# An attention step with q and k projected in two parts, the row maxima side by side, and VectorE's memory-only operations behind the others

## The chip, the core and the metric

The program runs on one core of a Trainium2 chip. Five engines work beside each other and meet at semaphores: TensorE (matmuls, PE in the profile, its weight loads PEld), VectorE (DVE), ScalarE (ACT), GpSimd (POOL) and SyncE, which issues DMAs (SP). The metric is the device time of one execution in microseconds. The kernel before has a median of 442.56 us over three runs (441.95 to 442.85).

## The reference

Three stages on x of shape (16, 2, 4096), float32. The tokeniser is a convolution and a projection, folded into one matmul here, and gives h of shape (16, 128, 256): 16 batches of 128 rows of 256. Then attention with a residual, then a mixture of experts with a residual. The attention, which the change touches:

```python
h = h + _L0_attn_ref(_layernorm(h, axis=-1), ...)
# inside, with 16 heads of 16:
q_lat = (x @ Wq_down).reshape(b, t, H, L)        # k_lat and v_lat likewise
q_c = einsum('bthl,ld->bhtd', q_lat, Wq_up_c)    # q_e, k_c, k_e and v likewise
q = concatenate([q_c, _apply_rope(q_e, cos, sin)], axis=-1)   # k likewise
scores = einsum('bhqd,bhkd->bhqk', q, k) * scale # the mask's sides follow
att = softmax(where(causal, scores, -inf), axis=-1)
y = einsum('bhqk,bhkd->bhqd', att, v)            # then y @ Wc
```

Each head reads 8 columns unrotated and 8 rotated. The experts route 512 tokens each to 8 experts and add the gated outputs to h.

## The kernel before, in words

Each engine has its own instruction list, written out by hand in the order in which it is to run; an instruction waits at semaphores, and what stands behind it on its engine waits with it. Nothing else sets the order.

The down and up projections of q, k and v are multiplied into one matrix `wqkv` in the beginning. Precise operands are held as two float16 parts, a high one and a low one (the rest), and a product is made of three terms: high by high, high by low, low by high. So `project` makes six matmuls (three terms, two halves of the 256 rows of the contraction): the first four read the high part of xT, the last two its low part.

The attention runs in 16 steps, one per batch b, b = 0 to 15; steps 3 to 10 are in a hardware loop of four steps a turn, the others are written out. Three batches are in work at once. Within step b:

- batch b+3: VectorE normalises it (`norm1`, L790, into `xhat`), TensorE transposes xhat (`xhat_t`, L490, into the PSUM bank `front`), ScalarE copies it to float16 (`high_xT`), and in the following step VectorE makes the low part (`low_xT`, L787).
- batch b+2: TensorE projects q and k (`qk`, L500, into the bank `qk_ps`), ScalarE saves the unrotated columns (`save_qk`, L1229), VectorE rotates the others (`rotate`, L800 and L802), joins them (`join`, L808) and splits k (`split_k`, L814 and L817); ScalarE makes the high part of q (`high_q`, L1241 in the code, shown as L1218 with the tile `parts`), VectorE its low part (`low_q`, L821). A DMA then transposes all parts.
- batch b+1: v is projected (`v`), and copied in two parts (`high_v`, `low_v`, L825).
- batch b: scores with queries in the partitions (L531, in two halves of 8 heads), VectorE takes the row maxima of each half (`row_max`, L834, 128x1024 from PSUM), splits them in two bfloat16 parts (`split_max`, L843 and L845), TensorE transposes them (`max_t`, L537, into `front`), ScalarE copies them (`save_mT`, tile `mT`), TensorE makes the scores again with keys in the partitions, the maxima subtracted (`scores_t`, L547 and L519, two halves), ScalarE takes the exponential of each half (`exp`, L1257).
- batch b-1: ScalarE copies the exponentials to float16 (`high_p`, two halves, shown as L1218 with the tile `ph`), GpSimd makes the low part (`low_p`, L372, two halves), TensorE multiplies with v (`values`, L559 to L561).
- batch b-2: VectorE divides by the sums (`divide`, a reciprocal at L851 and a product at L854), TensorE transposes and projects (`yn_t`, `out_proj`, L574), VectorE adds to the residual (`add_attention`, L859) and takes statistics (`stats`, L341 and L769); the rows go out by DMA.

Several small helpers have one line for many uses (`copy` is L1218), so rows are told apart by their tiles. VectorE's operations that touch SBUF alone are `norm1`, `join`, `split_k`, `low_q` and `stats`; all the others of a step read or write PSUM. `xhat_t(b+3)` waits for `norm1(b+3)`, and `values(b-1)` stands behind it on TensorE; the reciprocal of the next step waits for `values`.

Of the kernel before, what the change touches and what calls it, by code (L numbers as in the profile page):

```python
# [31 lines left out]
NB, T, C = 16, 128, 256  # L32
# [43 lines left out]
def at(base, n):  # L76

    return max(base + n, 0) if isinstance(base, int) else base + n if n else base


def build(nc, a, out, table):
    with ExitStack() as ctx:  # L82
# [358 lines left out]
        def _(pe):  # L441
# [50 lines left out]

            split_terms = [(i, j, k) for i, j in ((0, 0), (0, 1), (1, 0)) for k in range(CT)]

            def project(o, b, p, cols):

                for n, (i, j, k) in enumerate(split_terms):
                    if n == 2 * CT:
                        pe.wait_ge(xT_lo, at(b, 1))
                    x = mm(o, xT[p][:, i, k, :], wqkv[:, j, k, cols], start=n == 0, stop=n == len(split_terms) - 1)  # L500
                return x

            def qk(b, p):
                pe.wait_ge(xT_hi, at(b, 1))
                pe.wait_ge(rope_done, b)
                project(qk_ps[:, :], b, p, slice(0, 2 * C)).then_inc(qk_ready, 1)

            def v(b, p):
                pe.wait_ge(v_lo, b)
# [25 lines left out]
            def max_t(b):  # L535
                pe.wait_ge(mst_ready, at(b, 1))
                tr(mT_ps, mst[:, :], ident_bf[:, :]).then_inc(mT_ready, 1)  # L537

            def scores_t(b, p, half):
                if not half:  # L540
                    pe.wait_ge(mT_saved, at(b, 1))
                pe.wait_ge(row_maxed[half], at(b, 1))
                for left, right in ((kT[p], qT[p]), (pick, None)):
                    for j in range(4):
                        i = 4 * half + j
                        for s, rows in enumerate(sides):
                            mm(ring[half][:, s * 512 + j * P:s * 512 + (j + 1) * P], left[rows, i, :],  # L547
                               right[rows, i, :] if right else mT[rows, :], start=j == 0 and left is not pick, stop=False,
                               skip_group_check=True)
                masked(half, mask_kq, 1).then_inc(T_ready[half], 1)  # L550
# [20 lines left out]
            def out_proj(b):  # L571
                pe.wait_ge(ynT_saved, at(b, 1))
                for k in range(CT):
                    x = mm(tail[:, C:2 * C], ynT[:, k, :], wc[:, k, :], start=k == 0, stop=k == CT - 1)  # L574
                x.then_inc(attn_ready, 1)
# [18 lines left out]
            def step(b, r, has_xhat=True, has_front=True, has_v=True, has_tail=True, has_out=True, has_conv=False):  # L594
                p = r % 2
                scores_for_max(b, p, 0)
                scores_for_max(b, p, 1)
                if has_v:
                    v(at(b, 1), 1 - p)
                if has_out:  # L600
                    yn_t(at(b, -2))
                if has_front:
                    qk(at(b, 2), p)
                if has_conv:
                    conv(PAIRS - 1)
                if has_out:
                    out_proj(at(b, -2))
                max_t(b)
                scores_t(b, p, 0)
                scores_t(b, p, 1)  # L610
                if has_xhat:
                    xhat_t(at(b, 3))
                if has_tail:
                    values(at(b, -1), (r - 1) % 4, 0)
                    values(at(b, -1), (r - 1) % 4, 1)
# [141 lines left out]
        def _(ve):  # L757
# [13 lines left out]
            def aggregate(batches, done, count):  # L771

                for b in batches:
                    x = ve.bn_aggr(mv[:, b, :], st6[:, b, :])
                x.then_inc(done, 1)
                ve.wait_ge(done, count)
# [8 lines left out]
            def low_xT(b, p):  # L785
                ve.wait_ge(xT_hi, at(b, 1))
                tt(flat(xT[p][:, 1, :, :]), front[:, 0:C], flat(xT[p][:, 0, :, :]), ALU.subtract).then_inc(xT_lo, 1)  # L787
# [5 lines left out]
            def norm1(b):  # L793
                ve.wait_ge(xhatT_ready, b)
                normalise(b, xhat[:, :]).then_inc(xhat_ready, 1)

            def rotate(b):
                ve.wait_ge(qkc_saved, at(b, 1))
                rot = qk_ps[:, :].rearrange("p (h d) -> p h d", d=DH)[:, :, DE:]
                tt(rot1[:, :, :], rot, cos_t[:, :, :], ALU.mult).then_inc(s_rot1, 1)  # L800
                for i in range(2):
                    x = tt(rot2[:, :, i::2], rot[:, :, 1 - i::2], sin_t[:, :, i::2], ALU.mult)  # L802
                x.then_inc(s_rot2, 1)

            def join(b):
                ve.wait_ge(s_rot1, at(b, 1))
                ve.wait_ge(s_rot2, at(b, 1))
                tt(qk[:, :, DE:], rot1[:, :, :], rot2[:, :, :], ALU.add).then_inc(rope_done, 1)  # L808

            def split_k(b):  # L810
                ve.wait_ge(rope_done, at(b, 1))
                ve.wait_ge(qkT_in, 16 * b)
                k = qk[:, H:, :]
                cp(parts[:, H:, 0:2 * DH].rearrange("p h (i d) -> p h i d", i=2),  # L814
                   k.unsqueeze(2).to_broadcast([P, H, 2, DH])).then_inc(k_hi, 1)
                ve.wait_ge(k_hi, at(b, 1))
                tt(parts[:, H:, 2 * DH:3 * DH], k, parts[:, H:, 0:DH], ALU.subtract).then_inc(parts_ready, 1)  # L817

            def low_q(b):
                ve.wait_ge(q_hi, at(b, 1))  # L820
                tt(parts[:, 0:H, DH:2 * DH], qk[:, 0:H, :], parts[:, 0:H, 0:DH], ALU.subtract).then_inc(q_lo, 1)  # L821

            def low_v(b, p):
                ve.wait_ge(v_hi, at(b, 1))
                tt(vv[p][:, 1, :, 0:DH], v_ps[:, 0:C].rearrange("p (h d) -> p h d", d=DH), vv[p][:, 0, :, 0:DH],  # L825
                   ALU.subtract).then_inc(v_lo, 1)
# [40 lines left out]
            def step(b, r, has_front=True, has_v=True, has_out=True, has_next=True, has_conv=False, has_root=False):  # L867
                p, n, o = r % 2, at(b, 2), at(b, -2)
                if has_out:
                    divide(o)  # L870
                row_max(b, 0, at(b, 3) if has_front else NB)
                if has_front:
                    low_xT(n, p)
                row_max(b, 1, 0)
                split_max(b)
                if has_front:
                    rotate(n)
                if has_out:
                    add_attention(o)
                if has_front:  # L880
                    join(n)
                    split_k(n)
                if has_v:
                    low_v(at(b, 1), (r + 1) % 4)
                if has_root:
                    ve.wait_ge(first_root, ROOT_OPS)
                if has_next:
                    norm1(at(b, 3))
                if has_conv:
                    conv_stats(5)  # L890
                    conv_stats(6)
                    conv_stats(7)
                    ve.wait_ge(s_stats, NB)
                    aggregate(range(EARLY, NB), first_stats, 2)
                if has_out:
                    stats(o, s_stats2)
                if has_front:
                    low_q(n)

            def expert_bias(e, p):  # L900
                ts(b1e[p][:, :], b1[:, bass.ds(e, 1), :].rearrange("p a f -> p (a f)"), 1.0, None,
# [314 lines left out]
        def _(sc):  # L1216
# [8 lines left out]
            def save_qk(b):  # L1225
                sc.wait_ge(qk_ready, at(b, 1))
                sc.wait_ge(parts_ready, b)
                sc.wait_ge(q_lo, b)
                sc.activation(qk[:, :, 0:DE], qk_ps[:, :].rearrange("p (h d) -> p h d", d=DH)[:, :, 0:DE], ACT.Copy,  # L1229
                              scale=1.0 / QKSCALE).then_inc(qkc_saved, 1)  # L1230
# [54 lines left out]
            def step(b, r, has_front=True, has_v=True, has_tail=True, has_out=True, has_next=True, has_conv=False):  # L1285
                p, n = r % 2, at(b, 2)
                if has_tail:
                    high_p(at(b, -1), 0)
                    high_p(at(b, -1), 1)
                if has_out:  # L1290
                    save_ynT(at(b, -2))
                if has_v:
                    high_v(at(b, 1), (r + 1) % 4)
                if has_front:
                    save_qk(n)
                if has_conv:
                    save_conv(PAIRS - 1)
                save_mT(b)
                if has_front:
                    high_q(n)  # L1300
                exp(b, 0)
                exp(b, 1)
                if has_next:
                    high_xT(at(b, 3), 1 - p)
# [261 lines left out]
```

## Time and profile before

| what | us | share |
|---|---|---|
| median of three runs | 442.56 | |
| the profiled execution | 445.09 | |
| its span | 443.0 | |
| TensorE busy | 390.9 | 88% |
| VectorE busy | 326.7 | 74% |
| ScalarE busy | 236.5 | 53% |
| GpSimd busy | 211.1 | 48% |

The page divides the span into 40 equal slices of 11 us and gives for each the busy share in tenths and the granted TensorE clock in tenths of full speed:

```profile
PE   5988498899889988667998889999999999999992
DVE  1878958788878887767888777777777777757531
ACT  2634456766676667413300077575757575858530
POOL 3200633355435544419910455757585648472423
PEclk9999769999999999765899999999999999999998
```

The attention lies in slices 4 to 17. Busy shares don't tell what a step costs there: several engines are at 6 to 9 tenths, and the time of a step is set by the loop of waits that closes through them. So the rows to read are those of one step, engine by engine, with the start of each operation; the difference of two starts on one engine is what the first one takes of that engine, which is less than its duration in the rows, because the next one starts while it drains.

### The profile page before, as it was taken

How to read it: one execution, taken by the hardware profiler on the slowest of the kernel's cores; microseconds unless marked ns; L12 is line 12 of the kernel's file. 1: busy time of each engine (PE TensorE's matmuls, PEld its weight loads, DVE VectorE, ACT ScalarE, POOL GpSimd, SP SyncE). 2: the span in 40 equal slices, each digit the busy share in tenths (PEclk: the TensorE clock that was granted, in tenths of full speed). 3: DMA queues.
4: the chain of work that ended last, by engine and by line, in shares of the span. 5: the costliest groups of instructions: out<-in, count | busy, mean ns of one | idle time of the engine just before them, and what ended most of it. 6: DMA issues, size and time to landing. Idle time of an engine off the chain costs nothing.

```text
span 443.0 us, 10750 instructions
## 1 busy us (share of the span) xinstructions
PE 390.9 (88%) x4061; PEld 251.1 (57%) x4067; DVE 326.7 (74%) x741; ACT 236.5 (53%) x365; POOL 211.1 (48%) x162
## 2 busy tenths in 40 slices
PE   5988498899889988667998889999999999999992
PEld 3434165666566666455443447575767676767572
DVE  1878958788878887767888777777777777757531
ACT  2634456766676667413300077575757575858530
POOL 3200633355435544419910455757585648472423
PEclk9999769999999999765899999999999999999998
DMA  8925523354324654000050171827273737372413
GB/s 275 337 59 134 164 49 73 62 101 68 71 59 96 73 73 62 13 26 1 0 197 2 49 240 50 226 62 223 59 217 66 201 87 211 74 191 60 47 13 36
DMA packets 55608, 45.48 MB, mean 103 GB/s; under 512 B 35121, under 2 KB 51506, under 8 KB 54962
## 3 DMA queue, kind: packets, MB, share of 16 engines
q1 hardware_dynamic: 49426, 36.44, 31.1%
q0 software_dynamic: 6144, 8.52, 10.6%
q8 instruction: 25, 0.41, 0.4%
q14 instruction: 13, 0.11, 0.1%
HBM read 28.11 MB, written 8.45 MB: 83 GB/s over the span
## 4 chain that ended last, share of the span: by engine, by line
PE 41%; issue 5%; POOL 4%; DVE 4%; DMA 3%; ACT 1%; POOLq 0%; ACTq 0%; DVEq 0%
PE ring L712 18%; PE ring L731 9%; PE qk_ps L731 5%; PE front L731 5%; POOL rows L1463 3%; DMA token_rows<-rows 2%; PE front L582 1%; DMA got<-token_rows,token_of 1%; PE v_ps L697 1%; POOL got L1415 1%; PE tail L697 1%; DVE xwin L1176 0%; DVE x2T L1009 0%; ACT x2T L1218 0%; POOLq L82 0%
## 5 line engine op out<-in xcount | busy, mean ns | idle before, releaser
L372 POOL TENSOR_TENSOR ph<-pT,ph 128x1024 f16<-128x1024 f32 x31 | 65.5, 2134 | 94.8 <-ACT ph L1218 94.8
L712 PE MATMUL ring<-qkT,wh 128*128 128x512 f16 x384 | 85.2, 379 | 1.0 <-DVE qkT L1171 1.0
L1422 POOL DMA_INDIRECT out<-parts,token_of x32 | 68.4, 2138 | 34.4 <-DVE parts L1187 30.2
L1415 POOL DMA_INDIRECT got<-token_rows,token_of x32 | 42.1, 1315 | 69.1 <-DVE token_of L1149 38.6
L1379 ACT ACTIVATE xwin<-ring,b1e 128x512 f16<-128x512 f32 x64 | 44.0, 687 | 54.9 <-PE ring L712 51.2
L1176 DVE TENSOR_TENSOR xwin<-pT,xwin 128x512 f16<-128x512 f32 x64 | 44.2, 691 | 36.6 <-ACT pT L1384 36.5
L712 PEld LDWEIGHTS ring<-qkT,wh 128*128 128x128 f16 x384 | 37.0, 98 | 43.3 <-DVE qkT L1171 1.1
L1384 ACT ACTIVATE pT<-ring,b1e 128x512 f32<-128x512 f32 x64 | 43.5, 680 | 0.0
L731 PE MATMUL ring<-wh,xwin 128*128 128x256 f16 x384 | 43.2, 273 | 0.0
L731 PEld LDWEIGHTS ring<-wh,xwin 128*128 128x128 f16 x384 | 37.6, 98 | 4.4
L834 DVE TENSOR_REDUCE front<-ring 128x8 f32<-128x1024 f32 x32 | 39.1, 1226 | 1.3 <-PE ring L519 0.4
L1257 ACT ACTIVATE pT<-ring,lift 128x1024 f32<-128x1024 f32 x32 | 33.8, 1104 | 3.0 <-PE ring L519 3.0
L908 DVE SCALAR_TENSOR_TENSOR wh<-stage,wh 128x1024 f16<-128x1024 f32 x28 | 33.9, 1212 | 0.0
L500 PE MATMUL qk_ps<-wqkv,xT 128*128 128x512 f16 x96 | 26.6, 415 | 7.5 <-DVE xT L787 6.0
L666 PE MATMUL ring<-pick,ones_bf 128*128 128x512 bf16 x129 | 32.4, 394 | 0.5 <-issue 0.2
L1218 ACT ACTIVATE ph<-pT 128x1024 f16<-128x1024 f32 x32 | 32.1, 1060 | 0.0
L1277 ACT ACTIVATE wh<-stage 128x1024 f16<-128x1024 f32 x32 | 31.3, 1069 | 0.0
L1218 ACT ACTIVATE qkT<-v_ps 128x512 f16<-128x512 f32 x8 | 4.8, 598 | 40.5 <-PE v_ps L697 40.5
L559 PE MATMUL tail<-vv,ph 128*128 128x17 f16 x256 | 21.2, 172 | 3.0 <-DVE resid L859 2.2
L731 PE MATMUL front<-wh,xwin 128*128 128x256 f16 x192 | 22.6, 272 | 1.2 <-DVE token_of L1149 0.5
L559 PEld LDWEIGHTS tail<-vv,ph 128*128 128x128 f16 x256 | 20.1, 97 | 4.4 <-issue 3.6
L1463 POOL TENSOR_SCALAR rows<-resid,mv,rstd 128x256 f32<-128x256 f32 x16 | 22.4, 1412 | 0.1
(211 smaller groups left out, 772.5 us busy)
## 6 DMA issues: line engine op xcount, KB each, us to landing
stage<-in_w SPq DMA_DIRECT2D x16, 1024.0 KB, 7.5
stage<-in_wd SPq DMA_DIRECT2D x3, 1024.0 KB, 12.0
token_rows<-rows SPq DMA_DIRECT2D x1, 2112.0 KB, 9.3
out<-resid SPq DMA_DIRECT2D x16, 128.0 KB, 1.7
b<-in_b SPq DMA_DIRECT2D x1, 1024.0 KB, 20.8
later<-in_later SPq DMA_DIRECT2D x1, 777.0 KB, 17.6
xwin<-in_xwin SPq DMA_DIRECT2D x2, 384.0 KB, 9.5
early<-in_early SPq DMA_DIRECT2D x1, 644.0 KB, 14.4
```

The costliest lines, as they stand in the source:

```text
L372: e.tensor_tensor(ph[:, 1, h, :], pT[:, h, :], ph[:, 0, h, :], ALU.subtract).then_inc(p_lo[half], 1)
L559: mm(o, ph[:, 0, n, :], vv[p][:, 0, h, :], start=True, stop=False)
L712: x = mm(o, W1[p][i][:, k, f * P:(f + 1) * P], gT[j][:, k, :], start=n == 0, stop=n == len(split_terms) - 1)
L731: x = mm(o, hid[i][:, f, t * P:(t + 1) * P], W2[p][j][:, f, :], start=n == 0, stop=n == len(terms) - 1)
L834: ve.tensor_reduce(negmax[:, 8 * half:8 * half + 8], ring[half][:, :].rearrange("q (h k) -> q h k", h=8), AX.X, ALU.max, negate=True).then ...
L1176: tt(hid[1][:, f, :], relu[:, f % 4, :], hid[0][:, f, :], ALU.subtract).then_inc(hid_lo, 1)
L1218: return sc.activation(dst, src, ACT.Copy)
L1379: sc.activation(hid[0][:, f, :], h1, ACT.Relu, bias=bias, scale=1.0 / WSCALE).then_inc(hid_hi, 1)
L1384: sc.activation(relu[:, f % 4, :], h1, ACT.Relu, bias=bias, scale=1.0 / WSCALE).then_inc(relu_done, 1)
L1415: gp.indirect_dma_start(got[p][:, t, :], None, table, bass.IndirectOffsetOnAxis(ap=token_of[:, e, t:t + 1], axis=0)).then_inc(got_in[t], 16)
L1422: gp.indirect_dma_start(out_rows, bass.IndirectOffsetOnAxis(ap=token_of[:, e, t:t + 1], axis=0), contrib[:, t, :], None, compute_op=ALU.ad ...
L1463: x = gp.tensor_scalar(rows[:, b, 0:C], resid[:, b, :], mv[:, b, 0:1], rstd[:, b:b + 1], ALU.subtract, ALU.mult)
```

## The change

`qk` is cut in two. `qk_of_high` makes the four matmuls that read the high part of xT, at the old place; `qk_of_low` makes the two others behind `max_t`. TensorE waits for the low part (`xT_lo`) ahead of `max_t` now. On VectorE the two row maxima follow each other, `low_xT` goes behind `split_max`, `add_attention` and `low_v` ahead of `rotate`, and `norm1` ahead of `join`, `split_k`, `low_q` and `stats`. On ScalarE `save_qk` goes behind `save_mT`, and `high_q` between the two exponentials.

```diff
@@ -492,18 +492,27 @@
 
             split_terms = [(i, j, k) for i, j in ((0, 0), (0, 1), (1, 0)) for k in range(CT)]
 
-            def project(o, b, p, cols):
-
-                for n, (i, j, k) in enumerate(split_terms):
+            def project(o, b, p, cols, terms=range(len(split_terms))):
+
+                for n in terms:
+                    i, j, k = split_terms[n]
                     if n == 2 * CT:
                         pe.wait_ge(xT_lo, at(b, 1))
-                    x = mm(o, xT[p][:, i, k, :], wqkv[:, j, k, cols], start=n == 0, stop=n == len(split_terms) - 1)
+                    x = mm(o, xT[p][:, i, k, :], wqkv[:, j, k, cols], start=n == 0, stop=n == len(split_terms) - 1,
+                           skip_group_check=True)
                 return x
 
-            def qk(b, p):
+            def qk_of_high(b, p):
                 pe.wait_ge(xT_hi, at(b, 1))
                 pe.wait_ge(rope_done, b)
-                project(qk_ps[:, :], b, p, slice(0, 2 * C)).then_inc(qk_ready, 1)
+                project(qk_ps[:, :], b, p, slice(0, 2 * C), range(2 * CT))
+
+            def qk_of_low(b, p):
+                project(qk_ps[:, :], b, p, slice(0, 2 * C), range(2 * CT, 3 * CT)).then_inc(qk_ready, 1)
+
+            def qk(b, p):
+                qk_of_high(b, p)
+                qk_of_low(b, p)
 
             def v(b, p):
                 pe.wait_ge(v_lo, b)
@@ -600,12 +609,16 @@
                 if has_out:
                     yn_t(at(b, -2))
                 if has_front:
-                    qk(at(b, 2), p)
+                    qk_of_high(at(b, 2), p)
                 if has_conv:
                     conv(PAIRS - 1)
                 if has_out:
                     out_proj(at(b, -2))
+                if has_front:
+                    pe.wait_ge(xT_lo, at(b, 3))
                 max_t(b)
+                if has_front:
+                    qk_of_low(at(b, 2), p)
                 scores_t(b, p, 0)
                 scores_t(b, p, 1)
                 if has_xhat:
@@ -869,33 +882,33 @@
                 if has_out:
                     divide(o)
                 row_max(b, 0, at(b, 3) if has_front else NB)
-                if has_front:
-                    low_xT(n, p)
                 row_max(b, 1, 0)
                 split_max(b)
                 if has_front:
-                    rotate(n)
+                    low_xT(n, p)
                 if has_out:
                     add_attention(o)
-                if has_front:
-                    join(n)
-                    split_k(n)
                 if has_v:
                     low_v(at(b, 1), (r + 1) % 4)
+                if has_front:
+                    rotate(n)
                 if has_root:
                     ve.wait_ge(first_root, ROOT_OPS)
                 if has_next:
                     norm1(at(b, 3))
+                if has_front:
+                    join(n)
+                    split_k(n)
                 if has_conv:
                     conv_stats(5)
                     conv_stats(6)
                     conv_stats(7)
                     ve.wait_ge(s_stats, NB)
                     aggregate(range(EARLY, NB), first_stats, 2)
+                if has_front:
+                    low_q(n)
                 if has_out:
                     stats(o, s_stats2)
-                if has_front:
-                    low_q(n)
 
             def expert_bias(e, p):
                 ts(b1e[p][:, :], b1[:, bass.ds(e, 1), :].rearrange("p a f -> p (a f)"), 1.0, None,
@@ -1291,14 +1304,14 @@
                     save_ynT(at(b, -2))
                 if has_v:
                     high_v(at(b, 1), (r + 1) % 4)
-                if has_front:
-                    save_qk(n)
                 if has_conv:
                     save_conv(PAIRS - 1)
                 save_mT(b)
                 if has_front:
+                    save_qk(n)
+                exp(b, 0)
+                if has_front:
                     high_q(n)
-                exp(b, 0)
                 exp(b, 1)
                 if has_next:
                     high_xT(at(b, 3), 1 - p)
```

VectorE, the middle of a step within the loop, before; `rot` and `qk` are q and k, `parts` their split form, `vv` v, `xhat` the normalised rows:

```order
L800 TENSOR_TENSOR rot<-qk_ps,early 128x256 [waits qkc_saved]
L802 TENSOR_TENSOR rot<-qk_ps,early 128x128 x2
L859 ISA [waits attn_ready]
L859 TENSOR_TENSOR resid<-tail,resid 128x256
L808 TENSOR_TENSOR qk<-rot 128x32x8 [waits s_rot2,s_rot1]
L812 REGISTER_ALU [waits rope_done]
L814 CAST parts<-qk 128x16x32 [waits qkT_in]
L817 TENSOR_TENSOR parts<-qk,parts 128x16x16 [waits k_hi]
L825 TENSOR_TENSOR vv<-v_ps,vv 128x16x16 [waits v_hi]
L790 ISA [waits xhatT_ready]
L790 ISA
L790 TENSOR_SCALAR xhat<-resid,mv,rstd 128x256
```

The same engine and place in the changed kernel:

```order
L800 TENSOR_TENSOR xT<-front,xT 128x256 [waits xT_hi]
L872 ISA [waits attn_ready]
L872 TENSOR_TENSOR resid<-tail,resid 128x256
L838 TENSOR_TENSOR vv<-v_ps,vv 128x16x16 [waits v_hi]
L813 TENSOR_TENSOR rot<-qk_ps,early 128x256 [waits qkc_saved]
L815 TENSOR_TENSOR rot<-qk_ps,early 128x128 x2
L803 ISA [waits xhatT_ready]
L803 ISA
L803 TENSOR_SCALAR xhat<-resid,mv,rstd 128x256
L821 TENSOR_TENSOR qk<-rot 128x32x8 [waits s_rot2,s_rot1]
L825 REGISTER_ALU [waits rope_done]
L827 CAST parts<-qk 128x16x32 [waits qkT_in]
```

`rotate` now stands behind `low_xT`, the addition and `low_v`, and xhat has moved ahead of `join` and of the two instructions on `parts`.

TensorE, from the projection of q and k to the transposed scores, before; `mst` are the split maxima, `mT` their transposed copy, `pick` a constant:

```order
L500 MATMUL qk_ps<-wqkv,xT 128x512 [waits rope_done,xT_hi]
L500 MATMUL qk_ps<-wqkv,xT 128x512 x3
L500 MATMUL qk_ps<-wqkv,xT 128x512 [waits xT_lo]
L500 MATMUL qk_ps<-wqkv,xT 128x512
L574 MATMUL tail<-later,ynT 128x256 [waits ynT_saved]
L574 MATMUL tail<-later,ynT 128x256
L537 MATMUL front<-ident_bf,mst 128x128 [waits mst_ready]
L547 MATMUL ring<-qkT 128x128 [waits row_maxed_lo,mT_saved]
L547 MATMUL ring<-qkT 128x128 x7
L547 MATMUL ring<-mT,pick 128x128 x8
```

The same engine and place in the changed kernel:

```order
L501 MATMUL qk_ps<-wqkv,xT 128x512 [waits rope_done,xT_hi]
L501 MATMUL qk_ps<-wqkv,xT 128x512 x3
L583 MATMUL tail<-later,ynT 128x256 [waits ynT_saved]
L583 MATMUL tail<-later,ynT 128x256
L546 MATMUL front<-ident_bf,mst 128x128 [waits mst_ready,xT_lo]
L501 MATMUL qk_ps<-wqkv,xT 128x512 [waits xT_lo]
L501 MATMUL qk_ps<-wqkv,xT 128x512
L556 MATMUL ring<-qkT 128x128 [waits row_maxed_lo,mT_saved]
L556 MATMUL ring<-qkT 128x128 x7
L556 MATMUL ring<-mT,pick 128x128 x8
```

Two of the six matmuls on `qk_ps` have moved behind the transpose of `mst`, and that transpose waits for `xT_lo` as well.

## Rows read from the trace of the kernel before

**Rows 1.** Table of waits, 75 to 172 us: waiter, releaser, us, times, longest.
```profile
DVE rden L851 <- PE tail L561: 10.6, 11, 1.0
```

**Rows 2.** Timeline of VectorE, step b = 8: start, us, engine, line, operation.
```profile
115.18 0.26 DVE L851 RECIPROCAL rden<-tail 128x16 f32<-128x16 f32 x1 [1.00 <-PE tail L561]
...
116.02 1.23 DVE L834 TENSOR_REDUCE front<-ring 128x8 f32<-128x1024 f32 x1
...
117.16 0.41 DVE L787 TENSOR_TENSOR xT<-front,xT 128x256 f16<-128x256 f32 x1
...
117.49 1.22 DVE L834 TENSOR_REDUCE front<-ring 128x8 f32<-128x1024 f32 x1
...
118.80 0.19 DVE L843 CAST mst<-front 128x32 bf16<-128x32 f32 x1
...
119.19 0.42 DVE L800 TENSOR_TENSOR rot<-qk_ps,early 128x256 f32<-128x256 f32 x1
...
120.26 0.41 DVE L808 TENSOR_TENSOR qk<-rot 128x256 f32<-128x256 f32 x1
...
121.94 0.41 DVE L790 TENSOR_SCALAR xhat<-resid,mv,rstd 128x256 f32 x1
...
122.67 0.39 DVE L821 TENSOR_TENSOR parts<-qk,parts 128x256 f16<-128x256 f32 x1
...
124.07 0.26 DVE L851 RECIPROCAL rden<-tail 128x16 f32<-128x16 f32 x1 [1.01 <-PE tail L561]
```

**Rows 3.** Timeline of TensorE, the same step.
```profile
117.28 1.46 PE L500 MATMUL qk_ps<-wqkv,xT 128*128 128x512 f16 x6
...
118.58 1.03 PE L574 MATMUL tail<-later,ynT 128*128 128x256 f32 x4
...
119.44 0.22 PE L537 MATMUL front<-ident_bf,mst 128*128 128x128 bf16 x1
...
120.03 0.40 PE L547 MATMUL ring<-qkT 64*128 64x128 f16 x8 [0.37 <-ACT mT L1218]
...
120.92 0.40 PE L547 MATMUL ring<-qkT 64*128 64x128 f16 x8
...
122.40 0.44 PE L490 MATMUL front<-early,xhat 128*128 128x128 f32 x2 [0.52 <-DVE xhat L790]
```

**Rows 4.** Timelines of ScalarE and of GpSimd, the same step.
```profile
114.69 2.01 ACT L1218 ACTIVATE ph<-pT 128x1024 f16<-128x1024 f32 x2
...
118.78 0.38 ACT L1229 ACTIVATE qk<-qk_ps 128x256 f32<-128x256 f32 x1 [0.64 <-PE qk_ps L500]
...
119.70 0.28 ACT L1218 ACTIVATE mT<-front 128x128 bf16<-128x128 bf16 x1 [0.54 <-PE front L537]
...
120.79 0.63 ACT L1218 ACTIVATE parts<-qk 128x512 f16<-128x512 f32 x1 [0.82 <-DVE qk L808]
...
121.33 2.10 ACT L1257 ACTIVATE pT<-ring,lift 128x1024 f32<-128x1024 f32 x2
...
123.32 0.38 ACT L1218 ACTIVATE xT<-front 128x256 f16<-128x256 f32 x1
...
115.83 4.22 POOL L372 TENSOR_TENSOR ph<-pT,ph 128x1024 f16<-128x1024 f32 x2 [4.75 <-ACT ph L1218]
```

**Rows 5.** Timelines of GpSimd and VectorE, step 0; last, busy time and clock by stretch.
```profile
47.00 4.39 POOL L372 TENSOR_TENSOR ph<-pT,ph 128x1024 f16<-128x1024 f32 x2 [25.93 <-ACT ph L1218]
...
47.31 2.10 DVE L821 TENSOR_TENSOR parts<-qk,parts 128x256 f16<-128x256 f32 x1
...
54.00:64.00 10.00, 9.05 (x124) 5.92 (x125) 6.63 (x17) 5.71 (x8) 4.20 (x8) 0.51 0.29 55
```

**Rows 6.** Timeline of VectorE: second row maximum of steps 3 and 13; reciprocal behind.
```profile
72.94 1.22 DVE L834 TENSOR_REDUCE front<-ring 128x8 f32<-128x1024 f32 x1
...
161.61 1.22 DVE L834 TENSOR_REDUCE front<-ring 128x8 f32<-128x1024 f32 x1
...
167.50 0.26 DVE L851 RECIPROCAL rden<-tail 128x16 f32<-128x16 f32 x1 [0.58 <-PE tail L561]
```

## The prediction

> **What bounds the kernel now.** I read the page first. TensorE is busy 88% of the span, VectorE 74%, ScalarE 53%, GpSimd 48%, but the edited code runs only in the attention part, steps 0 to 15, so I went on with the clock and busy time by stretch, then with the table of waits for 75 to 172 us, and last with the timeline of one step, engine by engine. In the table of waits the reader is to see that VectorE's only large wait is for the last `values` matmul, at the reciprocal: 11 times about 1.0 us [rows 1]. VectorE is thus in the loop that sets the step, but so is TensorE.
>
> The timeline closes that loop. I measure all of it from R, the start of the second row maximum (117.49). From the reciprocal at 115.18 VectorE works without a gap to `norm1` at 121.94: 6.76 us. TensorE's transpose of xhat starts at 122.40, 0.46 later, and it is what had kept TensorE waiting. Behind it stand `values(b-1)`, and the next reciprocal starts at 124.07, 1.67 later [rows 2, 3]. 6.76 + 0.46 + 1.67 = 8.89, which is the step (115.18 to 124.07). The same step repeats: from 72.94 to 161.61 there are ten, 8.87 us each [rows 6]. `stats` and `low_q`, behind `norm1`, lie in the shadow of `values` and cost nothing. `join` and `split_k`, ahead of `norm1`, are paid in full.
>
> **The change, part by part.** The work is the same: the same six projection matmuls, the same copies. Only places and one wait move.
>
> 1. *VectorE up to `rotate`.* `low_xT` leaves the space between the row maxima and goes behind `split_max`. A 128x256 operation takes 0.33 us from start to start (117.16 to 117.49) and a row maximum 1.14 (116.02 to 117.16) [rows 2], so reciprocal to R becomes 0.84 + 1.14 = 1.98 instead of 2.31. From R: the cast of the maxima at 1.31 (118.80), as now; the operation behind that pair starts at 1.70 now (119.19), and I take 1.66 for `low_xT` there. It is done at 1.66 + 0.41 = 2.07. Then `add_attention` and `low_v`, 0.33 each, to 2.66, hidden in what follows.
>
> 2. *The new wait.* `max_t` now waits for `low_xT` too. Queued behind it on TensorE are `qk_of_low`, the transposed scores, xhat's transpose and `values`; ScalarE's copy of the maxima waits for it. It starts at about 2.13 instead of 119.44 - 117.49 = 1.95: 0.18 later [rows 3]. (`out_proj` is no bound any more: two projection matmuls, 2 x 1.30/6 = 0.43, have left the queue ahead of it.)
>
> 3. *`qk_of_low` behind `max_t`.* 0.43 us of work in a gap of 0.59 (119.44 to 120.03) in which TensorE waited for ScalarE's copy of the maxima [rows 3]. So `scores_t` starts at 2.13 + 0.59 = 2.72, and the two matmuls cost nothing; if the cover were too short they would cost at most 0.43. They end at about 2.63; ScalarE's `save_qk` follows the last by 0.20 (118.58 to 118.78) and `rotate` that by 0.41 (118.78 to 119.19) [rows 2 to 4]. `rotate` starts at 2.63 + 0.20 + 0.41 = 3.24, and VectorE waits 0.6 us for it. This wait is new: `rotate` now starts 1.5 us later than before (1.70).
>
> 4. *`norm1` ahead of `join` and `split_k`.* `rotate` is three instructions, 120.26 - 119.19 = 1.07 less the 0.33 of the addition: 0.74. `norm1` starts at 3.98 instead of 121.94 - 117.49 = 4.45. Behind it: `norm1` 0.33, `join` and `split_k` 121.94 - 120.26 = 1.68 less `low_v`'s 0.33, so 1.35, `low_q` 0.34, `stats` with its small one 122.67 - 121.94 - 0.33 = 0.40 [rows 2]. The reciprocal could start at 3.98 + 0.33 + 1.35 + 0.34 + 0.40 = 6.40.
>
> 5. *The loops compared.* VectorE: 6.40 + 1.98 = 8.38, no longer waiting for `values`. TensorE: `scores_t` 2.72, two halves of 0.89 (120.03 to 120.92), to 4.50; xhat's transpose at max(4.50, 3.98 + 0.46); reciprocal possible at 4.50 + 1.67 = 6.17; with 1.98: 8.15. GpSimd: `norm1` to `join` 0.33, to `high_q` 0.53, to the second exp 0.54, to `high_xT` 0.99, to `high_p` 0.27 (114.69 plus one step of 8.90 against 123.32), to `low_p` 1.14, both `low_p` 4.22 [rows 2, 4]: 8.02. ScalarE: the first row maximum waits for `high_xT` to be done, at 4.31 + 0.53 + 0.54 + 0.99 + 0.38 = 6.75; it is due at 6.40 + 0.84 = 7.24. The longest is VectorE's, 8.38 us, so a step gains 8.87 - 8.38 = 0.49 and ten gain 4.9. Bounds: 8.15 (the wait before `rotate` shorter by the difference), a gain of 7.2; 8.87 (the wait longer by 0.49), none. I take 8.38, since every piece of it is a row of the same step.
>
> 6. *Start and end.* In step 0 VectorE's `low_q` took 2.10 us instead of 0.39: it began at 47.31, after GpSimd's `low_p` had begun at 47.00 [rows 5]. ScalarE reaches `high_p` about 0.4 us later in the new order (`max_t` 0.2 later, `save_qk` and `high_q` ahead of the exps' ends), so this stall ends as much later; the first row-maximum pair is 0.33 shorter. TensorE waits some microseconds there, its granted clock is 0.51 from 54 to 64 us (the 1.2 GHz level) [rows 5], and at that clock `qk_of_low` is 0.86 long, over the 0.59 that hides it: +0.3. The later `max_t` adds 0.2 to 0.4. Step 2, back at full clock, gains as the others or more. Between a loss of 1.0 and a gain of 1.0 I take a gain of 0.4. At the end, step 13 has no `norm1`; there the reciprocal came 167.50 - 161.61 = 5.89 after R, waiting for TensorE [rows 6], and VectorE's new order gives 6.40 - 0.33 = 6.07 to 6.2: a loss of 0.3. Steps 14 and 15 have no front and keep their order. All later stages follow one another and shift as a whole.
>
> Sum: -4.9 - 0.4 + 0.3 = -5.0. The profiled execution took 445.09 us (span 443.0, and 2.1 around it) and would take 440.1. It lies 2.5 above the median of the timed runs, 442.56, so the forecast is 437.6.
>
> **What the trace says of VectorE beside GpSimd.** The memory-only operations now run from 3.98 to 6.40 after R. GpSimd's pair of `low_p` ends at 120.05 - 117.49 = 2.56 now [rows 4]; in the new order ScalarE's second exp lies behind `high_q`, and the pair runs from 7.8 to 12.0, that is to 3.6 of the next step. `norm1` clears it by 0.4 and the last operation by 1.4. `rotate` reads PSUM and ran at 119.19 for 0.42 inside a `low_p` without being stretched [rows 2, 4].
> The Trainium skill (GPSIMD Engine Reference, Key points) names the ones that contend: VectorE instructions with two SBUF inputs or in a two-port mode. By it `norm1`, with a single SBUF tensor, may run beside `low_p` unharmed, and the margin is 0.75, up to `join`; no row here shows `norm1` beside a `low_p`. By that rule the rival of a collision is less likely; by the row of `low_q`, taken for all memory-only operations, it is 0.4 away. The sum is the same by either.
>
> **Rivals.**
> - *Half of it comes back.* ScalarE has less slack than the sum says: `high_q` stands between the exps, and late by 0.45 it holds the first row maximum through `high_xT` (6.75 against 7.24). For: loop registers and waits add 0.1 here and there. Against: 0.5 of slack. A step of about 8.63: -2.4 - 0.2, 440.0.
> - *The step is TensorE's.* `rotate` waits less than I say and 8.15 holds: -7.2 - 1.0 + 0.3, 434.7. Against: the 0.6 is a sum of three measured latencies.
> - *The new wait eats all.* `max_t`, `qk_of_low`, `save_qk` and `rotate` follow one another; 0.5 more in that chain and the step stays 8.87: 442.6. For: it is the one stretch in which three engines hand over in turn.
> - *Slower: VectorE's memory-only run meets `low_p`.* Place: `norm1` or `join` at the front. It decides as soon as the pair of `low_p` ends 0.4 later, or VectorE is as much earlier. Price: an operation that falls in the middle of a `low_p` waits half of its 2.11, 1.05; a step then takes 8.38 + 1.05 = 9.43, ten lose 5.6: 448.2. For: `low_q` in step 0 shows it. Against: GpSimd's loop is 8.02, shorter than the step, so the pair is not late of itself.
>
> **Chances.** Forecast 0.56 (its own range 436 to 439.3), half 0.20, TensorE's step 0.08, eaten 0.08, slower 0.08. The range 435.0 to 441.0 leaves out the slower case, most of the eaten one and part of TensorE's. About 0.2% (0.9 us) is what a measurement can tell from no change. Faster: 0.56 + 0.20 + 0.08 = 0.84; same 0.08; slower 0.08.
>
> **What the new profile would show.** Row maxima 1.14 apart; the step 8.4 us; VectorE's wait for `values` gone from the reciprocal and a wait of some 0.6 for ScalarE's qk before `rotate`; TensorE's wait for xhat gone, its wait for the copy of the maxima shrunk from 0.37 to 0.1 or so; a new wait before `max_t` on `low_xT`; memory-only operations at 0.32 to 0.45 each. The forecast is wrong if the reciprocal still waits for `values`, if any of these operations shows 1 to 2 us in steps 3 to 12, or if the clock falls again after step 2.

## The result: 436.07 us, 0.986 of the kernel before

The changed kernel has a median of 436.07 us (435.84 to 436.52, four runs) against 442.25 (441.18 to 442.85) of the kernel before beside it: a ratio of 0.9859, 95% interval 0.9821 to 0.9898, a gain of 6.2 us. The forecast was 437.6, a gain of 5.0.

The page of the changed kernel, engine totals and the two rows by slice:

```profile
PE 390.1 (90%) x4067; PEld 248.8 (57%) x4067; DVE 326.9 (75%) x741; ACT 235.9 (54%) x365; POOL 211.6 (49%) x162
...
PE   5988589999999998478888899999999999999992
...
PEclk9999879999999999666999999999999999999997
```

The busy times are those of before within 1 us; the work is the same and the span is 434.5 instead of 443.0. TensorE shows 9 in all of slices 7 to 15, where it showed 8 and 9.

VectorE over one step in the changed kernel (start, us, engine, line, operation; R, the start of the second row maximum, is 111.26 + 1.14 = 112.40):

```profile
110.62 0.23 DVE L864 RECIPROCAL rden<-tail 128x16 f32<-128x16 f32 x1
...
111.26 2.36 DVE L847 TENSOR_REDUCE front<-ring 128x8 f32<-128x1024 f32 x2
...
114.04 0.41 DVE L800 TENSOR_TENSOR xT<-front,xT 128x256 f16<-128x256 f32 x1
114.55 0.42 DVE L872 TENSOR_TENSOR resid<-tail,resid 128x256 f32 x1
...
115.63 0.42 DVE L813 TENSOR_TENSOR rot<-qk_ps,early 128x256 f32<-128x256 f32 x1 [0.32 <-ACT qk L1242]
...
116.36 0.40 DVE L803 TENSOR_SCALAR xhat<-resid,mv,rstd 128x256 f32 x1
...
118.77 0.23 DVE L864 RECIPROCAL rden<-tail 128x16 f32<-128x16 f32 x1
119.04 0.42 DVE L867 TENSOR_TENSOR yn<-tail,rden 128x256 f32<-128x256 f32 x1
119.41 2.36 DVE L847 TENSOR_REDUCE front<-ring 128x8 f32<-128x1024 f32 x2
```

The step is 8.15 us (110.62 to 118.77), where it was 8.89 [rows 2]. The reciprocal no longer carries an idle time: it was 1.00 [rows 1, 2]. The one idle time that the rows still name on VectorE is 0.32 ahead of `rotate`. TensorE and GpSimd in the same step:

```profile
114.51 0.23 PE L546 MATMUL front<-ident_bf,mst 128*128 128x128 bf16 x1
114.58 0.59 PE L501 MATMUL qk_ps<-wqkv,xT 128*128 128x512 f16 x2
115.11 0.40 PE L556 MATMUL ring<-qkT 64*128 64x128 f16 x8
...
116.89 0.44 PE L490 MATMUL front<-early,xhat 128*128 128x128 f32 x2
...
118.46 0.40 PE L540 MATMUL ring<-qkT 64*128 64x128 f16 x8
```

```profile
111.99 4.22 POOL L372 TENSOR_TENSOR ph<-pT,ph 128x1024 f16<-128x1024 f32 x2 [4.02 <-ACT ph L1231]
```

`qk_of_low` fills the gap behind `max_t` (0.60 from 114.51 to 115.11, 0.59 before [rows 3]). Xhat's transpose follows the scores with no idle time; before it waited 0.52 [rows 3]. GpSimd's pair ends at 116.21, 0.15 before `norm1` starts. TensorE is now nearly full: it is busy 9.79 to 9.94 us in every 10 us from 75 to 145, where it was busy 8.60 to 9.12 before.

Ten steps, counted as in [rows 6], take 81.32 us (R of step 3 at 70.40 + 1.14 = 71.54, of step 13 at 151.72 + 1.14 = 152.86) against 88.67: 7.35 less. The rows:

```profile
70.40 2.36 DVE L847 TENSOR_REDUCE front<-ring 128x8 f32<-128x1024 f32 x2
...
151.72 2.35 DVE L847 TENSOR_REDUCE front<-ring 128x8 f32<-128x1024 f32 x2
...
159.01 0.23 DVE L864 RECIPROCAL rden<-tail 128x16 f32<-128x16 f32 x1
```

### The profile page after: what moved, and what is told of

It is laid out like the page before. It is cut to its first block, busy times and chain, and to the rows that moved or that the text cites. A ratio compares the mean times of both kernels' runs of the same rounds, so it can differ in the third digit from the quotient of the medians.

```text
span 434.5 us, 10772 instructions
## 1 busy us (share of the span) xinstructions
PE 390.1 (90%) x4067; PEld 248.8 (57%) x4067; DVE 326.9 (75%) x741; ACT 235.9 (54%) x365; POOL 211.6 (49%) x162
## 4 chain that ended last, share of the span: by engine, by line
PE 42%; issue 5%; POOL 4%; DVE 4%; DMA 3%; ACT 1%; POOLq 0%; ACTq 0%; DVEq 0%
PE ring L725 19%; PE ring L744 9%; PE qk_ps L744 5%; PE front L744 5%; POOL rows L1476 3%; DMA token_rows<-rows 2%; PE front L591 1%; DMA got<-token_rows,token_of 1%; POOL got L1428 1%; PE v_ps L710 1%; PE tail L710 1%; DVE xwin L1189 0%; DVE x2T L1022 0%; ACT x2T L1231 0%; POOLq L82 0%
## 5 line engine op out<-in xcount | busy, mean ns | idle before, releaser
L1270 ACT ACTIVATE pT<-ring,lift 128x1024 f32<-128x1024 f32 x32 | 35.2, 1107 | 10.3 <-PE ring L528 10.3
L847 DVE TENSOR_REDUCE front<-ring 128x8 f32<-128x1024 f32 x32 | 37.8, 1225 | 0.0
L501 PE MATMUL qk_ps<-wqkv,xT 128*128 128x512 f16 x96 | 28.6, 415 | 1.5 <-DVE wqkv L795 1.0
```

Of the source, the lines that this page charges most:

```text
L847: ve.tensor_reduce(negmax[:, 8 * half:8 * half + 8], ring[half][:, :].rearrange("q (h k) -> q h k", h=8), AX.X, ALU.max, negate=True).then ...
```

## The experiments

**1. `norm1` alone moved ahead.** The kernel before, on VectorE:

```diff
                 if has_out:
                     add_attention(o)
+                if has_root:
+                    ve.wait_ge(first_root, ROOT_OPS)
+                if has_next:
+                    norm1(at(b, 3))
                 if has_front:
                     join(n)
...
-                if has_root:
-                    ve.wait_ge(first_root, ROOT_OPS)
-                if has_next:
-                    norm1(at(b, 3))
```

> The kernel before with one edit on VectorE: norm1 ahead of join, split_k and low_v. Everything else as before. Theory: the change gained because it took join and split_k out of the loop through norm1, xhat's transpose and values; the same is had here, and then TensorE's loop binds: scores_t from 2.54 to 4.32 after R, the reciprocal at 5.99, the first row maximum 0.95 behind the scores at 5.88, so a step of 8.3 us instead of 8.9, ten of them -6: about 436.5 to 437.5 us, nearly all of the gain of the whole change. Rival: the other edits (q and k in two parts, the memory-only operations behind GpSimd's pair) are what makes room. Then norm1, at about 3.1 after R, meets the end of GpSimd's low_p at 3.2 or later and is stretched towards 1 us, the step stays near 8.7, and the time is 440 or above.

Measured: 440.55 us (438.64 to 442.91, ten runs) against 441.47, ratio 0.998 (0.9951 to 1.0008): no difference that can be told; the steps are 8.76 each, 0.11 less than before. VectorE, then GpSimd, in its trace:

```profile
113.72 0.41 DVE L859 TENSOR_TENSOR resid<-tail,resid 128x256 f32 x1
114.05 1.08 DVE L790 TENSOR_SCALAR xhat<-resid,mv,rstd 128x256 f32 x1
115.05 0.41 DVE L808 TENSOR_TENSOR qk<-rot 128x256 f32<-128x256 f32 x1
...
117.46 0.24 DVE L851 RECIPROCAL rden<-tail 128x16 f32<-128x16 f32 x1
...
118.52 1.23 DVE L834 TENSOR_REDUCE front<-ring 128x8 f32<-128x1024 f32 x1 [0.37 <-ACT xT L1218]
```

```profile
110.76 4.22 POOL L372 TENSOR_TENSOR ph<-pT,ph 128x1024 f16<-128x1024 f32 x2 [4.53 <-ACT ph L1218]
```

`norm1` took 1.08 us instead of 0.41 and was done 0.15 after the end of GpSimd's pair (114.98): the rival of this run was right. The addition ahead of it, which reads PSUM, was not stretched inside the same pair. And the row maximum now waits for `high_xT`: `join` comes late, `high_q` waits for it ahead of both exponentials, and what follows on ScalarE is late. A new loop has taken the place of the old one.

**2. `high_q` between the exponentials, added to that.** On ScalarE:

```diff
                 save_mT(b)
+                exp(b, 0)
                 if has_front:
                     high_q(n)
-                exp(b, 0)
                 exp(b, 1)
```

> The kernel before with two edits: norm1 ahead of join, split_k and low_v on VectorE, and high_q between the exponentials on ScalarE. Theory: with norm1 alone the step was 8.76, a loop of norm1 (stretched to the end of GpSimd's pair of low_p), join, high_q, both exponentials, high_xT, high_p and the pair; with high_q behind the first exponential that loop is 1.0 shorter and the step becomes 8.1 to 8.3, as in the changed kernel: 435.5 to 437 us. Rival: norm1 still stands ahead of the end of the pair and is stretched, so q and k in two parts and low_v and the addition ahead of rotate are needed too: a step of 8.5 or more, 439 us or above.

Measured: 435.60 us (434.67 to 436.65), ratio 0.9859 (0.9815 to 0.9902), the ratio of the whole change. Its steps are 8.30 on average, so the two moves, of `norm1` and of `high_q`, give 5.7 of the 7.35 us that the ten steps of the whole change gain. `norm1` is still stretched, to 0.77, but that costs nothing here: TensorE comes to xhat's transpose without a wait, and its own loop sets the step. The rest of the equal time comes from the beginning. In its trace two operations of step 0, which take 1.82 and 2.08 us in the changed kernel (run 7), are done as GpSimd's pair begins, at 44.07, and step 1's first row maximum comes 9.19 us after step 0's (34.91 to 44.10), against 12.98 before:

```profile
43.67 0.42 DVE L821 TENSOR_TENSOR parts<-qk,parts 128x256 f16<-128x256 f32 x1
44.01 0.17 DVE L990 SCALAR_TENSOR_TENSOR wr_parts<-later,wr_parts 128x16 f16<-128x16 f32 x1
44.10 1.22 DVE L834 TENSOR_REDUCE front<-ring 128x8 f32<-128x1024 f32 x1
```

**3. The changed kernel with `norm1` behind `join` and `split_k` again.**

```diff
                 if has_front:
                     rotate(n)
+                if has_front:
+                    join(n)
+                    split_k(n)
                 if has_root:
                     ve.wait_ge(first_root, ROOT_OPS)
                 if has_next:
                     norm1(at(b, 3))
-                if has_front:
-                    join(n)
-                    split_k(n)
```

> The changed kernel with one edit undone: norm1 stands behind join and split_k again. Theory (the place of norm1 is the gain): norm1 starts 1.35 later, at 5.3 after R, the reciprocal waits for values at 7.4, a step of 9.2 instead of 8.16: 446 to 448 us, slower than the kernel before. Rival (the split of q and k and the row maxima in a row are the gain): no more than 1 us from 436.1.

Measured: 467.05 us (466.29 to 468.10), ratio 1.0599 (1.0553 to 1.0644). The direction was as the theory had it, the size was not: ten steps of 11.1 on average instead of 9.2. Busy time of TensorE and its granted clock by stretch (us of the stretch, PE busy, PEclk, DMA share, GB/s), and its transpose of xhat:

```profile
109.00:110.00 1.00, 0.40 (x6) 1.00 0.00 1
110.00:111.00 1.00, 0.20 (x2) 1.00 0.00 0
111.00:112.00 1.00, 1.00 (x39) 0.97 0.00 0
112.00:113.00 1.00, 1.00 (x30) 0.50 0.69 135
113.00:114.00 1.00, 1.00 (x14) 0.50 1.16 212
114.00:115.00 1.00, 1.00 (x10) 0.50 0.96 177
115.00:116.00 1.00, 1.00 (x9) 0.82 0.00 0
...
110.80 0.44 PE L490 MATMUL front<-early,xhat 128*128 128x128 f32 x2 [1.41 <-DVE xhat L803]
```

TensorE idles 1.41 us for xhat, and then, after it has resumed, the clock falls to the 1.2 GHz level (0.97 from 111 to 112, 0.50 from 112). It falls so in every step. From xhat's transpose to the transpose of yn it then takes 4.85 us (110.80 to 115.65) against 3.56 in the changed kernel (116.89 to 120.45): 1.3 of the 1.9 us by which the steps exceed the expectation. That the idle time is what lowers the clock was not isolated by a run of its own and is not shown; the two come together in every step.

**4. The row maxima apart.** The changed kernel with `low_xT` between them:

```diff
                 row_max(b, 0, at(b, 3) if has_front else NB)
-                row_max(b, 1, 0)
-                split_max(b)
                 if has_front:
                     low_xT(n, p)
+                row_max(b, 1, 0)
+                split_max(b)
```

> The changed kernel with low_xT between the two row maxima again. Theory: VectorE is the bound, so the 0.33 us of low_xT is paid wherever it stands; in exchange max_t need not wait for it and the wait before rotate (0.32 in the changed kernel) goes to about nothing: a step of 8.1 to 8.2, 435.5 to 436.8 us. Rival (the row maxima in a row are a gain of their own): 0.33 a step more, 439.4 us.

Measured: 435.52 us (434.82 to 436.11), ratio 0.9881 (0.9842 to 0.9920). The steps are 8.23, 0.08 more than 8.15. The row maxima in a row are worth that and no more; as theory had it, `low_xT` is paid wherever it stands. Its reason, that VectorE is the bound, is not borne out: the row maximum starts 0.95 behind TensorE's scores here too (see part 5 below).

**5. q and k whole, on top of 4.** TensorE:

```diff
-                    qk_of_high(at(b, 2), p)
+                    qk(at(b, 2), p)
...
-                if has_front:
-                    pe.wait_ge(xT_lo, at(b, 3))
                 max_t(b)
-                if has_front:
-                    qk_of_low(at(b, 2), p)
```

> The changed kernel with q and k projected in one piece at the old place, no wait for the low part ahead of max_t, and low_xT between the row maxima. Theory: the last two projection matmuls fit either in the gap behind max_t or ahead of out_proj; save_qk stands behind save_mT and starts at 2.5 to 2.6 after R as before, so the step stays 8.2: 435.2 to 436.3 us, the same as with the row maxima apart alone. Rival: the split is a gain of its own, 0.3 to 0.4 a step: 439 us.

Measured: 436.68 us (434.54 to 439.44), ratio 0.9874 (0.9824 to 0.9924). Steps of 8.31 instead of 8.23. The split is worth 0.08 a step in the traces. The median is 0.4 above the expected range, and the time can't be told from run 4's.

**6. ScalarE's old order in the changed kernel.**

```diff
-                save_mT(b)
                 if has_front:
                     save_qk(n)
-                exp(b, 0)
+                save_mT(b)
                 if has_front:
                     high_q(n)
+                exp(b, 0)
                 exp(b, 1)
```

> The changed kernel with ScalarE's old order: save_qk ahead of save_mT, high_q ahead of both exponentials. Theory: save_mT then waits for qk_of_low and the copy of qk, scores_t starts 0.7 later, and both exponentials wait for join; the second ends near 7.3 after R, high_xT near 7.8, and the first row maximum waits for it: a step of 8.9 to 9.1, 443 to 446 us. Rival (ScalarE, busy 54%, has room for either order): 436 to 437 us.

Measured: 444.30 us (441.37 to 447.39, ten runs), ratio 1.0071 (1.0038 to 1.0103), steps of 8.91. As expected: an engine that is busy 54% of the span undoes the whole gain by the place of two of its operations. VectorE waits twice in such a step, for `values` and for ScalarE's copy of xT:

```profile
116.08 0.26 DVE L864 RECIPROCAL rden<-tail 128x16 f32<-128x16 f32 x1 [0.42 <-PE tail L570]
...
116.98 2.36 DVE L847 TENSOR_REDUCE front<-ring 128x8 f32<-128x1024 f32 x2 [0.18 <-ACT xT L1231]
```

**7. Two operations of step 0 moved.** In the changed kernel VectorE's last ones before step 1 stand beside GpSimd's first pair:

```profile
48.50 1.82 DVE L834 TENSOR_TENSOR parts<-qk,parts 128x256 f16<-128x256 f32 x1
50.24 2.08 DVE L1003 SCALAR_TENSOR_TENSOR wr_parts<-later,wr_parts 128x16 f16<-128x16 f32 x1
52.25 2.35 DVE L847 TENSOR_REDUCE front<-ring 128x8 f32<-128x1024 f32 x2
```

```diff
                 if has_conv:
+                    low_q(n)
                     conv_stats(5)
...
-                if has_front:
+                if has_front and not has_conv:
                     low_q(n)
...
             step(0, 0, has_out=False, has_conv=True)
+            step(1, 1, has_out=False, has_root=True)
             ve.wait_ge(wr_hi, 1)
             ve.scalar_tensor_tensor(wr_parts[:, 1, :, :], ...).then_inc(wr_lo, 1)
-            step(1, 1, has_out=False, has_root=True)
```

> The changed kernel with two operations of VectorE moved in the beginning: low_q of step 0 ahead of the convolution's statistics, and the low part of the router's weights behind step 1. In the changed kernel they took 1.82 and 2.08 us beside GpSimd's first pair of low_p. Theory (VectorE is held while a low_p runs, and step 1 starts when it is free): step 1's row maxima start 3.4 earlier; then norm1 of step 1 waits for GpSimd's roots, which end 1.4 before norm1's place in the changed kernel: a gain of 1.4 us, more if TensorE's clock no longer falls: 433 to 434.8 us. Rival (the two operations are hidden by something else that is late): 435.5 to 436.5.

Measured: 432.76 us (432.24 to 433.97), ratio 0.9783 (0.9742 to 0.9823), just below the expected range. The trace of this kernel shows the second moved operation unhindered (the first, at 43.81, took 0.42), and the wait that follows:

```profile
47.17 2.36 DVE L847 TENSOR_REDUCE front<-ring 128x8 f32<-128x1024 f32 x2
...
54.38 0.41 DVE L803 TENSOR_SCALAR xhat<-resid,mv,rstd 128x256 f32<-128x256 f32 x1 [2.01 <-POOL rstd L364]
...
56.29 0.17 DVE L1005 SCALAR_TENSOR_TENSOR wr_parts<-later,wr_parts 128x16 f16<-128x16 f32 x1
```

The router's low part takes 0.17 instead of 2.08. Step 1's first row maximum comes 10.02 us after step 0's (37.15 to 47.17) instead of 13.44 (38.81 to 52.25), the expected 3.4; 2.0 of it goes into `norm1`'s wait for GpSimd's roots.

**8. The same moves with the row maxima apart.** The edits of 4 and 7 together.

> The same two moves in the kernel with low_xT between the row maxima. Theory: the two changes add up: 0.3 to 0.6 below the former run, 432.5 to 434.5 us. Rival: as for the former run, 435 to 436.

Measured: 434.62 us (433.22 to 435.37), ratio 0.9834 (0.9792 to 0.9876), just above the expected range and above run 7: the two changes did not add up.

**9 to 11. Three kernels side by side.** The changed kernel as it is:

> The changed kernel as it is, beside the two others of this group on one chip. Step 8.15; 435.5 to 436.6 us, 0.983 to 0.988 of the kernel before.

Measured: 434.90 us (433.14 to 436.94), ratio 0.9839 (0.9792 to 0.9886), 0.6 below the expected times and within the expected ratios. The kernel of run 7:

> The changed kernel with the two moves in the beginning, again, on the chip of the two others: 432 to 434 us, 2 to 3.5 below the changed kernel. If its first result was the chip's and not the kernel's, less than 1 below it.

Measured: 433.14 us (432.33 to 433.44), ratio 0.9801 (0.9759 to 0.9843): 1.8 us below the changed kernel beside it, a little less than expected, and the two ranges barely overlap. It is the fastest kernel of this group, as it was of runs 2, 5, 7 and 8, which were timed together. And the kernel before with only the four moves of runs 2 and 7:

> The kernel before with four moves: norm1 ahead of join, split_k and low_v; high_q between the exponentials; low_q of step 0 ahead of the statistics; the router's low part behind step 1. Theory (the place of norm1 and of high_q is all of the steady gain, the beginning is a second one): a step of 8.3, step 1 starting 3 us earlier: 432 to 434 us, within 1 us of the changed kernel with the same two moves in the beginning. Rival (q and k in two parts are worth something of their own): 1.5 us or more behind it.

Measured: 436.12 us (434.88 to 436.89), ratio 0.9865 (0.9821 to 0.9908). This one was missed by 2 to 4 us. Its steps are 8.31 against 8.15, 1.6 us over ten. Its beginning is longer too: from step 0's first row maximum to step 3's reciprocal 30.8 us (37.55 to 68.36) against 29.8 and 30.1 in the two traces of run 7's kernel. In step 2, where the clock is low (0.66 from 60 to 64 us), `rotate` waits 1.96 us for the copy of q and k, which stands ahead of `save_mT` there. The rival (the rest of the change has a worth of its own) was right: some 3 us together. Run 2 did not show it, since its beginning was good without the two moves: from step 0's first row maximum to step 3's reciprocal it took 30.65 us (34.91 to 65.56), as much as here. So in this kernel the two moves gained nothing that can be seen in the traces.

## Why the prediction was right, and where it was off

- *What bounds the kernel before.* Right: the loop through `norm1`, xhat's transpose and `values`. The wait at the reciprocal is gone, and run 3, which puts `join` and `split_k` back into that loop, is slower than the kernel before.
- *Parts 1 to 4, the chain to `norm1`.* `rotate` was to start at 3.24 after R: 3.23 (115.63). `norm1` at 3.98: 3.96. The reciprocal at 6.40: 6.37. `max_t` at 2.13: 2.11. The wait before `rotate` was to be 0.6; from start to start, as I counted, it is 0.41 (0.74 from `low_v` at 114.89, less 0.33), and the row's 0.32 counts from `low_v`'s end. It is shorter since the addition starts 0.51 behind `low_xT` and not 0.33; that changed nothing, since `rotate` waits for q and k anyway.
- *Part 5, the term that was mis-sized.* From the reciprocal to the first row maximum I took 0.84 us from [rows 2] as VectorE's own. In the kernel before a part of it was a wait for TensorE's scores, which start just behind `values` there. The scores and the product between reciprocal and row maximum, in the same step as [rows 2]:

```profile
115.07 0.40 PE L531 MATMUL ring<-qkT 64*128 64x128 f16 x8
115.47 0.42 DVE L854 TENSOR_TENSOR yn<-tail,rden 128x256 f32<-128x256 f32 x1
```

The row maximum, at 116.02, comes 0.55 behind the product and 0.95 behind the start of the scores; the 0.95 is the same, within 0.01, in every step of the hardware loop, in this kernel and in the changed one. In step 12 of the changed kernel, behind that loop, it comes 0.82 behind the scores and 0.34 behind the product:

```profile
142.89 0.40 PE L540 MATMUL ring<-qkT 64*128 64x128 f16 x8
...
143.10 0.23 DVE L864 RECIPROCAL rden<-tail 128x16 f32<-128x16 f32 x1
143.37 0.42 DVE L867 TENSOR_TENSOR yn<-tail,rden 128x256 f32<-128x256 f32 x1
143.71 2.35 DVE L847 TENSOR_REDUCE front<-ring 128x8 f32<-128x1024 f32 x2
```

So VectorE's own time from reciprocal to row maximum is 0.61, the other 0.2 of the 0.84 was a wait, and VectorE's loop is 6.37 + 0.61 + 1.14 = 8.12 and not 8.38.

- *Part 5, the longest loop.* I named VectorE's. With 8.12 it is not: TensorE's, which I had worked out as 8.15, closes last, by 0.03. In the changed kernel the row maximum still comes 0.95 behind the scores (118.46 to 119.41), 0.37 behind the product, and TensorE idles some 0.1 to 0.2 in 10 us. Ten steps gained 7.35 and not 4.9, so the sum is short by 2.4 for this term. With 7.35 in its place it gives 435.2, against the measured 436.07 and, in run 9, 434.90. That the forecast was off by 1.5 and not by 2.4 is luck, not a better reading of the rest.
- *Part 6, the start.* I took a gain of 0.4 between -1 and +1. From step 0's first row maximum to step 3's R it was 34.58 us before (38.36 to 72.94), and 32.73 and 34.65 in two executions of the changed kernel (38.81 to 71.54, 35.68 to 70.33): it differs between executions by more than the edit can be worth, with the place at which the clock falls and rises again (0.50 from 56 to 60 us in both; from 52 to 56 it was 0.69 in the first and 0.50 in the second, from 60 to 64 it was 0.96 and 0.71). The term stays open within 1 us either way.
- *The end.* A loss of 0.3 in step 13: the reciprocal came 6.15 after R (152.86 to 159.01) instead of 5.89 [rows 6].
- *The profiled execution and the median.* The sum was made against an execution of 445.09 us; the trace of the changed kernel, at 436.52, is 8.6 below it, while the medians differ by 6.2. The profiled execution of before lies 2.8 above the median beside which the change was timed, so the two traces together show more than the change gives: the steady steps' 7.35, less 0.3 at the end, agree with the timed 6.2 and 7.0 (run 9) only within the 1 us that the start leaves open.
- *The rivals.* "The step is TensorE's", 8.15 a step, is what happened, and I gave it 0.08 against 0.56 for the forecast's own range; its 434.7 was too low for the first timing, since the start did not gain 1.0 in every execution, and near the 434.90 of run 9. Its reason was another one: `rotate` starts where I had it, and what was too long was the 0.84. "VectorE meets `low_p`" did not happen here, but by 0.15 us and not by the 0.4 I gave, since the step is shorter. Runs 1 and 2 show the stretch itself, 0.67 and 0.36 us of `norm1` in a step, and run 2 shows that it costs nothing where TensorE's loop is longer. "ScalarE" did not bind in the changed kernel and did in run 6.
- *`norm1` beside `low_p`.* I had it as possibly unharmed, since it has one SBUF tensor. Run 1 shows it stretched from 0.41 to 1.08 us beside `low_p`, so it counts among the operations that are held. The Trainium skill (GPSIMD Engine Reference, Key points) names VectorE instructions with two SBUF inputs or in a two-port mode as those that contend with GpSimd. By that, `norm1` would have to run in such a mode; no run here shows that it does, and its duration, 0.40 beside 0.42 for an operation with two inputs of the same size, does not tell.

## What to carry to other kernels

When an operation stands behind a wait, its distance to the next one on its engine is not its own length: look for the same pair somewhere where nothing is waited for, before it goes into a sum. Moving what another engine waits for ahead of what nobody waits for gains only as far as the next loop, so work out the two or three loops behind the first, here VectorE's, TensorE's, and the one through ScalarE and GpSimd, which undid the first half of the change when it was made alone. Put VectorE's operations that GpSimd stretches where GpSimd is idle, and see in the trace that they meet it at all: in the changed kernel two of them held step 1 back by 3.4 us, and moving them gave the fastest kernel of this study (432.76 and 433.14 us, 1.8 below the changed kernel beside it), while in the kernel of run 2 the same two cleared GpSimd's pair where they stood.

## What the runs showed of the hardware

- Three kinds of VectorE operations on SBUF alone, when they met a `low_p` of GpSimd, ended within 0.3 us of its end: 1.08 us instead of 0.41 (`norm1`, run 1), 1.82 instead of 0.42, and 2.08 instead of 0.17 for 128x16 elements (step 0 of the changed kernel). Two GpSimd operations of 2.1 us back to back let one VectorE operation through between them (50.24). Those that read PSUM keep their time beside it (0.41, run 1). So do the twelve aggregations of step 0, though they touch SBUF alone: 0.91 us together beside a pair (run 11, 46.99, the pair from 46.95) and 0.91 ahead of it (run 2, 42.73).
- TensorE's granted clock fell to the 1.2 GHz level in every step of run 3, where TensorE idled 1.41 us once a step, and it stayed at full speed in steps 3 to 12 of the changed kernel (1.00 in every stretch from 64 to 165). That was not expected; the kernel was to lose 1% and lost 6%.
- The time up to step 0's first row maximum differs by 4.5 us between the thirteen traces (34.91 to 39.40 us), and by 3.1 between two executions of the same kernel (38.81 and 35.68, the changed one). What sets it stays open.
